# Where layer 1's expert results are stored, and who gathers and weighs them

### What does this kernel compute?

```python
gate_hidden = einsum('nh,erh->ner', x, W_A)
scores = sqrt(sum(gate_hidden * gate_hidden, axis=-1))
topk_scores, topk_idx = top_k(scores, 2);  topk_w = softmax(topk_scores)
g  = einsum('ner,efr->nef', gate_hidden, W_B);  up = einsum('nh,efh->nef', x, W_up)
y  = einsum('nef,ehf->neh', silu(g) * up, W_down)
out = einsum('neh,ne->nh', y, w_full)          # w_full: topk_w at the chosen experts
# layer: x = x + 0.5*ffn(layernorm(x));  x = x + mixer(layernorm(x));  x = x + 0.5*ffn(layernorm(x))
```

### Which lines change?

Layer 1's results are stored in the order of the expert tiles by plain DMAs of SyncE. The one-hot choices and the slots of a half are kept for its four groups, and `find_places` works out for each (token, choice) the row its result has in that order. Each mixer group is fetched by 16 indirect DMAs of GpSimd (`gather`); ScalarE multiplies the gathered rows by their weights in place (`mix_act_weigh`), and VectorE adds them with two wide additions. GpSimd no longer holds layer 1's scatters back for ticks, the row numbers of layer 1's results are no longer computed on VectorE, and the second run of layer 1 is to be stored by tick 16 instead of 24 of the fourth mixer period. Layer 2 keeps its indirect stores, with counters of its own.

```diff
...
 REG = max(len(h) for h in HALVES) * GT * P + P
 RUN_TILES = [len(h) * GT * K2 + E - 1 for h in HALVES]
 HT = max(RUN_TILES)
-RUNS = [(layer, half) for layer in range(2) for half in range(2)]
+HMAX = max(len(h) for h in HALVES)
 REG_ALL = TOK + P
...
     return period + tick / TICKS
-MARKS = [(0, 0, 0), (N_R, 0, START[1] - 17), (MIX0, 0, STORED[0] + 1), (MIX0 + CUT - 1, 24, STORED[1]),
+MARKS = [(0, 0, 0), (N_R, 0, START[1] - 17), (MIX0, 0, STORED[0] + 1), (MIX0 + CUT - 1, 16, STORED[1]),
          (MIX0 + CUT + 1, 4, STORED[1]), (END0 + 1, 0, START[3] - 5), (END0 + 2, 0, LAST_SLOT)]
...
             ch.sync()
             v.sem_inc(tab_ready, 1)
+        def find_places(ch, q):
+            n = len(HALVES[q]) * GT * K2
+            ch(v.tensor_tensor(shift_e, tend, ntl, ALU.subtract))
+            ch.sync()
+            ch(v.scalar_tensor_tensor(out=shift_e, in0=shift_e, scalar=float(P), in1=cst[:, C_REG:C_REG + E], op0=ALU.mult, op1=ALU.subtract))
+            ch.sync()
+            ch(v.tensor_tensor(below[:, 0:n, :], flat(OHs).rearrange("p (n e) -> p n e", e=E)[:, 0:n, :],
+                               shift_e.unsqueeze(1).broadcast_to([P, n, E]), ALU.mult))
+            ch.sync()
+            ch(v.tensor_reduce(row_f[:, 0:n], below[:, 0:n, :], AX.X, ALU.add))
+            ch.sync()
+            at = slice(HALVES[q][0], HALVES[q][-1] + 1)
+            ch(v.tensor_tensor(flat(places[:, at, :, :]), row_f[:, 0:n], flat(slot_f)[:, 0:n], ALU.add))
+            ch.sync()
+            v.sem_inc(r["places_ready"], 1)
         def sweep(q):
             sp.wait_ge(zidx_ready, q + 1)
...
         E_XT, E_HT, E_Y = slice(0, P), slice(P, 3 * P), slice(3 * P, 4 * P)
         regs = [pe.alloc_register(f"expert{w}") for w in range(12)]
+        def store_of(s):
+            n = 0 if s < FIRST[2] else 1
+            return n, (s - n * FIRST[2]) % YO, (s - n * FIRST[2]) // YO + 1
         def experts_pe(slot):
             def expert_of(j):
...
                 act.wait_ge(e["made"], batches(slot - 1))
                 old = tile_of(slot - 1 - EV - L_DN)
                 if old:
-                    act.wait_ge(e_stored[old[2] % YO], (old[2] // YO + 1) * 16)
+                    n, u, count = store_of(old[2])
+                    act.wait_ge(e_stored[n][u], count * 16)
                 first = 0 if rows else P if hidden else 3 * P
                 end = 4 * P if result else 3 * P if hidden else P
                 act.activation(ev[:, (slot - 1) % EV, first:end], B[2][:, first:end], ACT.Copy).then_inc(e["kept"], 1)
...
             tile = tile_of(slot - L_UP)
             if tile:
                 q, j, s = tile
-                v.wait_ge(e_in[s % XR], (s // XR + 1) * 16)
-                after(v, e_stored[s % YO], s // YO * 16)
-                v.scalar_tensor_tensor(out=y_row[:, s % YO:s % YO + 1], in0=xr[:, s % XR, C_E2:C_E2 + 1],
-                                       scalar=exp_f[q][:, j:j + 1], in1=xr[:, s % XR, C_TOKEN:C_TOKEN + 1],
-                                       op0=ALU.is_equal, op1=ALU.add).then_inc(e["row_ready"], 1)
+                if q >= 2:
+                    n, u, count = store_of(s)
+                    v.wait_ge(e_in[s % XR], (s // XR + 1) * 16)
+                    after(v, e_stored[n][u], (count - 1) * 16)
+                    v.scalar_tensor_tensor(out=y_row[:, u:u + 1], in0=xr[:, s % XR, C_E2:C_E2 + 1],
+                                           scalar=exp_f[q][:, j:j + 1], in1=xr[:, s % XR, C_TOKEN:C_TOKEN + 1],
+                                           op0=ALU.is_equal, op1=ALU.add).then_inc(e["row_ready"], 1)
                 v.wait_ge(e["silu_ready"], s + 1)
                 old = tile_of(slot - L_UP - HH)
                 if old:
...
                 v.tensor_tensor(hh[:, s % HH, :], sg[:, s % 2, :], B[s % 2][:, 0:F], ALU.mult).then_inc(e["h_ready"], 1)
         def experts_sp(slot):
+            tile = tile_of(slot - L_STORE)
+            if tile and tile[0] < 2:
+                q, j, s = tile
+                n, u, count = store_of(s)
+                sp.wait_ge(e["kept"], batches(slot - L_STORE + L_DN))
+                sp.dma_start(ys[q][j * P:(j + 1) * P, :], ev[:, (slot - L_STORE + L_DN) % EV, E_Y]).then_inc(e_stored[n][u], 16)
             tile = tile_of(slot + 4)
             if tile:
                 q, j, s = tile
...
                     sp.wait_ge(scattered[q], len(HALVES[q % 2]) * 16 * GT * K2)
                 row = sp.value_load(tab_row[q][0:1, j:j + 1], min_val=0, max_val=E * REG + SPARE - P)
                 after(sp, e["silu_ready"], s - XR + 1)
-                after(sp, e["row_ready"], s - XR + 1)
+                after(sp, e["row_ready"], s - XR + 1 - FIRST[2])
                 sp.dma_start(xr[:, s % XR, :], xg[q][bass.ds(row, P), :]).then_inc(e_in[s % XR], 16)
         def experts_pool(slot):
             tile = tile_of(slot - L_STORE)
-            if tile:
+            if tile and tile[0] >= 2:
                 q, j, s = tile
-                wait_on(pool, e["row_ready"], s + 1)
+                n, u, count = store_of(s)
+                wait_on(pool, e["row_ready"], s + 1 - FIRST[2])
                 wait_on(pool, e["kept"], batches(slot - L_STORE + L_DN))
-                pool.indirect_dma_start(yg[q], bass.IndirectOffsetOnAxis(ap=y_row[:, s % YO:s % YO + 1], axis=0),
-                                        ev[:, (slot - L_STORE + L_DN) % EV, E_Y], None).then_inc(e_stored[s % YO], 16)
+                pool.indirect_dma_start(yg[q - 2], bass.IndirectOffsetOnAxis(ap=y_row[:, u:u + 1], axis=0),
+                                        ev[:, (slot - L_STORE + L_DN) % EV, E_Y], None).then_inc(e_stored[n][u], 16)
         def run_stored(eng, q):
-            end = FIRST[q] + RUN_TILES[q % 2]
+            end = FIRST[q] + RUN_TILES[q % 2] - FIRST[q // 2 * 2]
             for u in range(YO):
-                wait_on(eng, e_stored[u], 16 * len(range(u, end, YO)))
-        def load_results(layer, g, semaphores):
-            rows = yg[2 * layer + half_of(g)][g * GT * P * K2:(g + 1) * GT * P * K2, :]
-            sp.dma_start(G[:, g % 2, :, :, :], rows.rearrange("(t p c) d -> p t c d", p=P, c=K2)).then_inc(semaphores[g % 2], 16)
+                wait_on(eng, e_stored[q // 2][u], 16 * len(range(u, end, YO)))
+        def gather(g, part):
+            t, c = divmod(part, K2)
+            if part == 0:
+                wait_on(pool, r["places_ready"], half_of(g) + 1)
+                if g >= 2:
+                    wait_on(pool, m["xhT_made"], 2 * (g - 1))
+                if g in (0, CUT):
+                    run_stored(pool, half_of(g))
+            pool.indirect_dma_start(G[:, g % 2, t, c, :], None, ys[half_of(g)],
+                                    bass.IndirectOffsetOnAxis(ap=places[:, g, t, c:c + 1], axis=0)).then_inc(arrived[g % 2], 16)
+        def mix_act_weigh(g):
+            act.wait_ge(arrived[g % 2], (g // 2 + 1) * 16 * GT * K2)
+            for c in range(K2):
+                for t in range(GT):
+                    row = G[:, g % 2, t, c, :]
+                    last = act.activation(row, row, ACT.Copy, scale=WR[:, g * GT + t, c:c + 1])
+            last.then_inc(m["weighed"], 1)
+        def load_results(g):
+            rows = yg[half_of(g)][g * GT * P * K2:(g + 1) * GT * P * K2, :]
+            sp.dma_start(G[:, g % 2, :, :, :], rows.rearrange("(t p c) d -> p t c d", p=P, c=K2)).then_inc(arrived_f[g % 2], 16)
         def combine(ch, g):
             for c in range(K2):
...
                 ch.sync()
         def mix_x1(ch, g):
-            v.wait_ge(arrived[g % 2], (g // 2 + 1) * 16)
-            combine(ch, g)
+            v.wait_ge(m["weighed"], g + 1)
+            row = X[:, rows_of(g), 0:D]
+            for c in range(K2):
+                ch(v.tensor_tensor(row, row, G[:, g % 2, :, c, :], ALU.add))
+                ch.sync()
             v.sem_inc(m["x1_ready"], 1)
         def mix_x1_stats(ch, g):
...
             sweep(1)
             for g in range(GROUPS + 1):
                 p = MIX0 + g
-                if g in (0, CUT):
-                    fill(p, 0)
-                    run_stored(sp, half_of(g))
-                    if g:
-                        sp.wait_ge(m["xhT_made"], 2 * (g - 1))
-                    load_results(0, g, arrived)
                 fill(p, 2)
                 if g < GROUPS:
                     mix_sp_x1(g)
-                fill(p, 10)
-                if g + 1 < GROUPS and g + 1 != CUT:
-                    after(sp, m["xhT_made"], 2 * g)
-                    load_results(0, g + 1, arrived)
                 fill(p, 29)
                 if g == CUT:
                     sweep(2)
...
                     route_place(ch, 0, g)
                     set_up()
                     tables(ch, 0)
+                    find_places(ch, 0)
                     start_counts(ch)
             fill(N_R, 3)
             route_place(ch, 0, GROUPS - 1)
             tables(ch, 1)
+            find_places(ch, 1)
             start_counts(ch)
```

(46 more changed lines are left out.)

### Where does the old version spend its time?

One profiled execution on the slowest core, in us unless ns is written; L12 is line 12 of the kernel. 1 busy time (PEld: TensorE's weight loads), 2 busy tenths in 40 slices (PEclk: granted clock), 3 DMA queues, 4 the chain that ended last, 5 costly groups with the idle time before them and its releaser, 6 DMA issues.

```text
span 1391.6 us, 19585 instructions
## 1 busy us (share of the span) xinstructions
PE 1024.0 (74%) x4248; PEld 592.3 (43%) x4257; DVE 816.5 (59%) x3300; ACT 590.3 (42%) x1241; POOL 589.8 (42%) x616
## 2 busy tenths in 40 slices
PE   5674999765887886887846738769869877799950
PEld 2231555433544444444433323444544543455530
DVE  5943565512466577486586876765766756144424
ACT  3312555332635435535424324363464454355530
POOL 0673477774223225425424151054254274655430
PEclk9857999897999999998986958989989999899985
DMA  9112222223201102201012021022021022334334
GB/s 285 63 55 62 57 82 81 74 80 89 77 22 51 48 22 64 64 24 56 22 44 68 5 68 41 8 64 62 26 64 35 26 78 55 96 117 128 112 112 124
DMA packets 97627, 94.29 MB, mean 68 GB/s; under 512 B 15072, under 2 KB 85600, under 8 KB 97248
## 3 DMA queue, kind: packets, MB, share of 16 engines
q1 hardware_dynamic: 80224, 56.99, 15.2%
q0 software_dynamic: 17280, 35.95, 7.7%
HBM read 48.58 MB, written 48.63 MB: 70 GB/s over the span
## 4 chain that ended last, share of the span: by engine, by line
PE 44%; DVE 26%; ACT 11%; issue 9%; POOL 5%; DMA 4%; SPq 0%; DVEq 0%; ACTq 0%; POOLq 0%
PE bank L584 10%; PE bank L593 8%; PE bank L415 5%; DVE arena L678 5%; PE bank L836 4%; POOL rows_by_expert L514 4%; PE bank L603 3%; DVE arena L427 3%; ACT arena L615 2%; PE bank L888 2%; DVE arena L637 2%; PE bank L876 2%; ACT arena L993 2%; ACT arena L710 2%; PE bank L963 2%
## 5 line engine op out<-in xcount | busy, mean ns | idle before, releaser
L659 POOL DMA_INDIRECT results_by_token<-arena x284 | 276.3, 973 | 395.8 <-ACT arena L615 322.4
L584 PE MATMUL bank<-WUG,arena 128*128 x568 | 315.0, 638 | 60.4 <-DVE arena L637 52.2
L514 POOL DMA_INDIRECT rows_by_expert<-arena x256 | 253.7, 991 | 188.8 <-DVE arena L507 80.4
L593 PEld LDWEIGHTS bank<-WDT,arena 128*128 128x128 f32 x1136 | 164.5, 202 | 291.7 <-issue 291.5
L637 DVE TENSOR_TENSOR arena<-arena,bank 128x256 f32<-128x256 f32 x284 | 119.0, 419 | 274.3 <-ACT arena L621 273.5
L593 PE MATMUL bank<-WDT,arena 128*128 x1136 | 205.7, 306 | 86.7 <-ACT arena L615 84.0
L615 ACT ACTIVATE arena<-bank 128x512 f32<-128x512 f32 (+2 forms) x294 | 171.6, 584 | 138.6 <-PE bank L603 115.6
L621 ACT ACTIVATE arena<-bank,arena 128x256 f32<-128x256 f32 x284 | 135.1, 476 | 169.6 <-PE bank L584 169.0
L415 PE MATMUL bank<-WAT,arena 128*128 128x512 f32 x256 | 140.7, 648 | 34.1 <-ACT arena L422 32.8
L422 ACT ACTIVATE arena<-bank 128x512 f32<-128x512 f32 x128 | 76.0, 596 | 193.5 <-PE bank L415 188.0
L584 PEld LDWEIGHTS bank<-WUG,arena 128*128 128x128 f32 x568 | 93.6, 200 | 81.7 <-issue 78.2
(11 more groups left out here) (189 smaller groups left out, 1276.3 us busy)
## 6 DMA issues: line engine op xcount, KB each, us to landing
arena<-rows_by_expert SPq DMA_DIRECT2D x284, 66.0 KB
arena<-results_by_token SPq DMA_DIRECT2D x16, 1024.0 KB, 6.0
results_by_token<-arena POOLq DMA_INDIRECT x284
rows_by_expert<-arena POOLq DMA_INDIRECT x256
layer<-arena SPq DMA_DIRECT2D x8, 512.0 KB, 3.6
out<-arena SPq DMA_DIRECT2D x8, 512.0 KB, 3.6
rows_by_expert<-no_rows SPq DMA_DIRECT2D x4, 528.0 KB, 10.0
rows_by_expert<-no_rows SPq DMA_DIRECT2D x32, 66.0 KB, 2.2
```

The costliest lines, as they stand in the source:

```text
L514: pool.indirect_dma_start(xg[2 * n + half_of(g)], bass.IndirectOffsetOnAxis(ap=slots[k % 4][:, t, c:c + 1], axis=0), X[:, g * GT + t, :], ...
L584: pe.matmul(B[s % 2][:, :], ev[:, (slot - L_UP) % EV, E_XT], WUG_[:, bass.ds(expert_of(j) * (2 * F), 2 * F)], start=True, stop=True).then_ ...
L593: last = pe.matmul(B[2][:, E_Y], ev[:, (slot - 1) % EV, P + c * P:P + (c + 1) * P], WDT_[:, bass.ds(expert_of(j) * (2 * D) + c * D, D)], s ...
L659: pool.indirect_dma_start(yg[q], bass.IndirectOffsetOnAxis(ap=y_row[:, s % YO:s % YO + 1], axis=0), ev[:, (slot - L_STORE + L_DN) % EV, E_ ...
```

### How long did it take before?

| | |
|---|---|
| time, median of 3 runs | 1395.8 us (1393.6 to 1397.75) |
| the profiled execution: time, span | 1393.3 us, 1391.6 us |
| TensorE busy | 1024.0 us, 74% of the span |
| VectorE busy | 816.5 us, 59% |
| ScalarE busy | 590.3 us, 42% |
| GpSimd busy | 589.8 us, 42% |
| chain that ended last | TensorE 44%, VectorE 26%, ScalarE 11%, issue 9%, GpSimd 5%, DMA 4% |

### What was expected?

GpSimd was taken to set the pace where the change acts first, one indirect DMA every 1.25 us. Terms of -3, +14 and -11 us summed to 0, giving 1395 us, range 1374 to 1416.

### Faster or slower?

Run time went up by 0.66%.

The changed kernel took 1404.64 us (median of 6 runs, 1400.98 to 1409.5) against 1395.87 us before: a ratio of 1.0066, 95% interval 1.0046 to 1.0087. It is slower by 9 us. The profiled execution took 1404.09 us, its span is 1402.2 us.

The account below looks back on a forecast made before the run.

Parts of the forecast that it names:

- the sum of zero: Whole kernel: first group -3 us, seven later groups +14, VectorE's lost row calculations -11, together 0.
- strongest way to a slower time: Every group: ScalarE blocked by the weighing stalls expert tiles, 4 us more each, VectorE's relief hidden; about 1418 us.
- GpSimd's queue and the first hole: At 290 to 320 us: scatters go at once without expert stores on GpSimd, closing TensorE's idle hole of 18.5 us.
- the gain is given back at the first group: First group: gathers, ScalarE copies and wide adds take 31 us against 11 for load and weighted adds, +20 against -18.5.
- the pace: First stage: no longer paced by GpSimd, it should bring some 5 us more.
- The first group was to come 3 us earlier: First group: +20 us of fetching and weighing, -18.5 for the hole and some 5 from the pace, about 3 us earlier.
- the weighing with its additions: First group: sixteen ScalarE copies, 6.4 us, and two wide adds, 2.2, replace sixteen weighted adds of 4.4 us.
- the weighing over all groups: Seven later groups: weighing behind ScalarE's output copies ends adds near 430.7 us against 428.7, +2 us each, +14.
- VectorE's lost work: VectorE loses 142 row calculations of 0.21 us, 30 us busy; a good third, 11 us, was put on the path.

### Why was the prediction wrong?

**The main cause.** The kernel is 9 us slower because ScalarE weighs the gathered rows. With that part alone put back on VectorE, the changed kernel took 1384.4 us, against 1404.6 with it and 1395.6 before. Done alone on the kernel before, it cost 8.3 us. ScalarE runs in program order, and every expert tile needs it twice; sixteen copies (4.8 us), and at the first group the wait of 25 us for the gathers ahead of them, hold up the tiles, and VectorE's additions then wait for a tile that was caught behind the copies. VectorE's idle time ahead of the tiles' products, put down to ScalarE, rose from 273.5 to 350.7 us. With the weighing of groups 1 to 4 moved ahead of the last output copies of the group before and of the tile behind them, and nothing else changed, the kernel took 1398.3 us, about 6 less. The Trainium skill, "Perfetto Trace Analysis", section "Optimizing Scalar/DVE Operations", says that moving work from VectorE to ScalarE may make sense if VectorE is saturated. Here it was busy 59% of the span before the change, and the 20 us are what the move cost.

**The forecast as a whole.** 1395 us was given as the likeliest, with 1374 to 1416 as range; the time, 1404.6, lies in the range, but the sum of zero was off by 9 us and slower was given only 0.38. It would have been off by about 14 but for 5.2 us that came back at the very end of the program, which no term of the sum stands for: that is luck. The prediction's own strongest way to a slower time, ScalarE blocked by the weighing so that expert tiles stall too, is what happened, though not with its 4 us in every group.

**Right: GpSimd's queue and the first hole.** It was said that TensorE idled 18.5 us at 290 to 320 us because scatters queued behind expert stores, and that the first half's last store would land near 317 instead of 335.5 us. In the changed kernel it landed at 316.1 and gathering began at 317.0 (at 320.2 with the weighing on VectorE).

**Right: the gain is given back at the first group.** Sixteen gathers in a row were sized at 22.4 us to the landing and took 21.3, 14.8 more than the load they replace (16 were forecast); in their place, a single load moved the last reduction from 1391.9 to 1373.4 us. The Trainium skill, "DMA: Bandwidth & Descriptors", section "Anatomy of one DMA — SWDGE (gpsimd) path", gives about 2.0 us plus the bytes over 436 GB/s for one DMA from GpSimd, 2.15 us for these 64 KB, by estimate; the trace agrees roughly, with 2.49 us from the issue of the last gather to its landing. It is the sixteen issues, 1.25 us apart, that make 21 us.

**The steps that failed at the first group: the pace and the weighing.** The first group was to come 3 us earlier; its rows were stored 5.1 us later (352.6 against 347.5). "A first stage no longer paced by GpSimd should bring some 5 more" did not happen: gathering began 18.5 us before the old load, which is the hole alone. And the weighing with its additions was to cost 4.2 us more than the old additions (6.4 of copies less 2.2 of shorter additions). From the landing of the rows to their store it was 14.3 us instead of 5.5, so 8.8 more: the sum had no expert tile between weighing and additions here, and VectorE waited 5.1 us for one. These two, less the 1 us by which the gathers were cheaper than forecast, make up the 8 us by which this group was misjudged.

**Nearly right in size, wrong in place: the weighing over all groups.** With 2 us at each later boundary it was sized at 18 us in all; putting it back gave 20. Copies took 0.30 us each, not 0.40, and the cost sits in the periods that are dense with expert tiles (7.7 us in one) and not in those without.

**The other gain: VectorE's lost work.** Of the 142 row calculations the prediction put "a good third, 11 us, on the path". VectorE's busy time did fall by 33 us. But with the weighing out of the way the whole rest of the change gained 11 us, 5.2 of them at the very end, so about 6 where work is done; the prediction's terms for that rest sum to about 19 (18.5 for the hole, 5 for the pace and 11 on VectorE, less 16 for gathers instead of the load). The missing 5 of the pace are one part; how much of the 11 us was there stays open, since the row calculations were not put back alone. One reason to expect little of them can be read from the kernel before: ahead of the tiles' products VectorE was idle for 274.3 us, and 273.5 of it was put down to ScalarE. That is an argument, not a test.

**Missed: what could have run behind the wait.** The gathers were counted as latency of one group, and that price was about right. It was not seen that they stop all expert tiles, since in each engine's program the first group's work stands ahead of the second run's tiles: TensorE idled 29.1 us there, against 6.85 before. With eleven more tiles scheduled ahead of that point, and the weighing left on ScalarE, the kernel took 1395.9 us, 8.8 less. So the loss of 9 us can be made good in this way as well.

**What stays open.** The weighing costs 8 us alone and 20 with the rest. The longer wait of ScalarE explains little of the other 12 by itself: up to the first group's store the weighing cost 5.5 us alone and 6.5 with the rest. The difference lies in the two periods after it (0.9 and 2.5 us alone, 5.5 and 7.7 with the rest), and no run separates how much of it is the aftermath of the stop and how much the denser packing of tiles that the new schedule asks of the first four groups. Its moved mark (tick 24 to 16) was not undone by itself. Also, the times by group are of one execution each, and that of the kernel with the weighing on VectorE was 5.5 us faster than its own median, so they are a little flattering.

### What carries over to other kernels?

Engines run in program order, so before moving work to an engine with idle time, ask which other work stands behind it in that engine's program, and what the moved piece waits for: an engine busy 42% of the time can still be the wrong host. Where a group must wait for a serial chain of small DMAs, schedule independent tiles ahead of the wait on every engine that takes part, or the latency becomes an idle stretch of all of them. And when two changes come together, run each alone: here a gain of 11 us and a loss of 20 made a small loss that looks like nothing happened.

### What did the runs show of the hardware?

GpSimd started an indirect gather of 128 rows of 512 bytes every 1.25 us and an indirect scatter every 1.27 us, where nothing else stood in its program between them.

ScalarE's copies with a scale taken from memory ran at 0.30 us each in a row of sixteen (4.78 us), its activations with scale and bias at 0.40 (3.18 us for eight). VectorE added 128x1024 values in 1.24 us, against 2.2 us for eight weighted additions of 128x128. The Trainium skill, "ScalarE: Activation LUTs", section "What ACT_TABLE_LOAD costs", gives 186 ns and 0.833 ns for each element, 93 ns more for a scale or a bias that is read per partition from memory and 93 ns less back to back; by that estimate the two forms take 0.29 and 0.39 us, and the trace agrees.

TensorE's granted clock was 0.50 while it idled (320 to 340 us), 0.53 between 344 and 348, and 1.00 from 348 to 360; it was again 0.67 and 0.50 between 360 and 368, after a stretch in which TensorE was busy 0.99 of 4 us. The Trainium skill, "TensorE: Matmul & The Clock Gate", Part 1, says that idleness throttles the engine to half of 2.4 GHz and activity releases it; the trace agrees at both ends.

The end held a surprise of 5.2 us in favour of the change. From the last instruction of VectorE to the end of the span it was 14.4 us in the kernel before and in the kernel before with the weighing on ScalarE, and 9.2 us in the changed kernel and 9.1 us with the weighing back on VectorE. In that stretch SyncE waits for TensorE's sequencer at the closing branch, 8.9 us in the first two and 2.9 to 3.0 in the others. The stretch was 9.1 to 9.2 us in the three other variants of the changed kernel that ended there too, so it goes with the program and not with one execution. No work of the change lies there; why the branch is reached sooner was not tried.
